# Two rows per block on POOL, a bias moved behind the masked scores, and two pieces placed singly, in a four-layer graph network

## The chip, the cores and the metric

The kernel runs on one core of one Trainium2 chip. The metric is the device time of one execution in microseconds (us); lower is better. The core's engines work side by side and meet only through semaphores: PE (TensorE: matmuls and transposes), DVE (VectorE), ACT (ScalarE), POOL (GpSimd) and SP (SyncE, which here issues all the DMAs).

## What is computed

Eight graphs of 2048 nodes with 128 features go through four layers, each of the form "x = layernorm(x + layer(x))". Layers 0, 2 and 3 multiply with a normalized adjacency matrix. Layer 1 is an attention whose scores are a sum over 128 features of relu(q + k), for every pair of nodes:

```python
x = _layernorm(x + _L0_gnn_ref(x, adj, W0, b0))     # (D^-1/2 (A+I) D^-1/2) x W0^T + b0
h = relu(q[:, None, :, :] + k[:, :, None, :])       # layer 1: q = x WQ, k = x WK
score = einsum('bijd,d->bij', h, p)
att = softmax(score + mask)                         # mask: -1e22 where adj <= 0
x = _layernorm(x + matmul(att, x))
x = _layernorm(x + _L2_gnn_ref(x, adj, W2, b2))     # like layer 0, with |A+I| for the degrees
x = _layernorm(x + _L3_gnn_ref(x, adj, W3, b3))     # like layer 0, without the I
```

Nearly all the work is in layer 1: 8 x 2048 x 2048 x 128 values of relu(q + k).

## The kernel before, in words

**Blocks and groups.** The kernel goes through 128 attention blocks: eight graphs (c) of 16 blocks (t). A block is 128 nodes i against all 2048 nodes j. It has 32 groups, and a group has four rows. One row is, for one node i, the array [128 features x 2048 nodes j] of relu(q + k). PE multiplies the four rows of a group with a window holding p's signs, and so adds the sums over the features to four lines of the scores in PSUM (`score_rows`, line 1269). The 32 groups of a block fill 128 lines of scores, in four banks of 512.

**Who makes the rows.** Of the 32 groups 20 are of kind D and 12 of kind A (2, 5, 7, 10, 13, 15, 18, 21, 23, 26, 29, 31). The rows of kind A are made by ACT (line 861), those of kind D by DVE as a max (line 1110). Each kind has a ring of two group buffers: group 3 is written where group 0 stood, group 4 where group 1 stood, and so on. Whoever writes a row waits until PE has used the group that stood there before (`rows_used`); PE waits for the rows (`rows_ready`). A few rows go elsewhere. POOL makes row 3 of group 1 (`POOL_ROW`, line 679) in each block that has a block before it, 127 in all, and row 3 of group 30 where a layer's sum is taken (`SUM_ROW`, line 691). DVE makes one or two of ACT's rows (line 1090, "lent") in blocks in which ACT has extra work.

**What else stands in a block.** Work is tied to places; a place is a group of a block, and every engine goes through the places in order. Behind row 0 of group 1, DVE takes the masked scores of the block before (line 1048): four banks, score + mask with a running maximum, each as soon as PE has filled the bank, then the maximum (line 1052). A bank is PE's again when its masked scores are read (`scores_read`). ACT takes the exponentials at place 5; PE transposes and multiplies the weights at places 6 to 23; DVE loads and makes the next mask at place 24 (line 1037) and normalizes the block's output at places 27 and 30, for which POOL computes 1/deviation (lines 668 and 670).

**Layer steps.** Layers 0, 2 and 3 of other graphs run in the gaps. A layer has four steps of 512 nodes; layer2 has its steps in blocks 2 to 5 of a pass, layer3 in 6 to 9, layer0 in 10 to 13. Blocks 14, 15, 0 and 1 have none. The first pass has only layer0 and the last only layer2 and layer3. There are 84 steps in the attention blocks; four more come before them and eight after them. A step multiplies 16 pieces of the adjacency with scaled nodes on PE (`add_piece`, line 1183, two matmul records each) at the places that `PIECES_AT` lists: pieces 3 to 5 ahead of group 0, 6 ahead of group 1, 8 and 9 ahead of group 10, 11 ahead of group 18, 12 to 15 ahead of group 23. SP goes through the same list and, at each piece's place, waits until the piece is used and loads the one four further on. At the same place numbers SP also issues the other loads, the next block's mask at place 19 (`MASK_LOAD_AT`) among them, in one queue. DVE adds the layer's bias at place 20 (`BIAS_AT`, line 966); the layer's sum comes at place 31, POOL's 1/deviation for it (lines 662 and 664) at place 1 of the next block, and the normalizing on DVE (line 997) at place 8.

**POOL's row before.** POOL waits for the first bank of the masked scores to be read, for q and k, and for the place in the ring:

```python
g, u = POOL_ROW                                     # (1, 3)
pool.wait_ge(scores_read, block_of(c, t) * CHUNKS + 1)
pool.wait_ge(rows_used["D"], n * N_OF["D"] + (RANK[g] + 1))
```

`rows_used["D"]` begins at 2 (the ring's length) and counts used groups, and RANK is a group's number among those of kind D. So group 1 (RANK 1) needs every D group of the block before to be used, and group 3 (RANK 2) needs group 0 of its own block to be used as well.

Of the kernel before, what the change touches and what calls it, by code (L numbers as in the profile page):

```python
# [30 lines left out]
def build(nc, x, adj, w0, b0, wq, wk, p, w2, b2, w3, b3, out):  # L31
    B, N, D = x.shape
    T = N // P
    CHUNKS = N // BANK
    PER = BANK // P
    STEPS = T // PER
# [26 lines left out]
    EVICT = {0: 4, 6: 9, 10: 13, 14: 17, 18: 22, 23: 27, 28: 31}  # L63
    SUM_UNIT = {0: 3, 6: 8, 10: 12, 14: 16, 18: 21, 23: 25, 28: 33}
    BLOCK = {"layer2": 2, "layer3": 6, "layer0": 10}
    PIECES_AT = {-4: [0, 1, 2], 0: [3, 4, 5], 1: [6], 4: [7], 10: [8, 9], 14: [10], 18: [11], 23: [12, 13, 14, 15]}
    SELF_AT, TURNED_AT, PROJECT_AT, SUM_AT, ROOT_AT, NORM_OUT_AT, STORE_AT = 18, 28, 28, 31, 33, 40, 41
    SCALE_AT = {"layer2": [-25, -20, -15, -10], "layer3": [-5, -3, -1, 11], "layer0": [-5, -3, -1, 16]}
    BIAS_AT, FIRST_LOAD_AT = 20, -8
    QK = {"turn": 46, "copy": 49, "q": 50, "q_out": 54, "k": 55, "q_store": 56, "q_split": 58, "k_out": 59,  # L70
          "q_high": 61, "k_store": 61, "q_pair_store": 62, "k_split": 76, "k_high": 78, "k_pair_store": 79}
    X1_AT, X2_AT, X0_AT = 28, 34, 45
# [9 lines left out]
    with ExitStack() as ctx:  # L82
# [3 lines left out]
        def sem(name):  # L86
            return ctx.enter_context(nc.semaphore(name))
# [120 lines left out]
        gs_ready = sem("gs_ready")  # L208
# [27 lines left out]
        scores_read = sem("scores_read")  # L236
# [12 lines left out]
        att_rstd_ready = sem("att_rstd_ready")  # L249
        att_output = sem("att_output")  # L250
        pool_row_ready = sem("pool_row_ready")
        lent_row_ready = sem("lent_row_ready")
        sum_begun = sem("sum_begun")
        pool_sum_row_ready = sem("pool_sum_row_ready")
# [9 lines left out]
        def masked_at(t):  # L264
            return (1, 1)


        POOL_ROW = (1, 3)

        def has_pool_row(c, t):  # L270
            return t > 0 or not one_of(c, FIRST)

        def pool_rows(c, t):
            return max(c * T + (T + t - 1), 0)


        SUM_ROW = (30, 3)
# [26 lines left out]
        OPENING, FIRST, LAST, CLOSING = -2, -1, B - 2, B - 1  # L304

        def one_of(c, *which):
            return c in which

        def block_of(c, t):
            return c * T + (T + t)  # L310

        def layer_of(c, name):
            if one_of(c, OPENING):
                return 0
            if one_of(c, CLOSING):
                return {"layer2": 3 * B - 2, "layer3": 3 * B - 1}[name]
            return c * 3 + {"layer2": 2, "layer3": 3, "layer0": 4}[name]
# [14 lines left out]
        def steps_at(c, place, at):  # L332
            return [(name, s) for name in side_layers(c) for s in range(STEPS) if place == start_of(name, s) + at]
# [316 lines left out]
        def _(pool):  # L650
# [18 lines left out]
                pool.wait_ge(att_variance_ready, m + 1)  # L669
                pool.tensor_tensor(att_rstd[:], att_var[:], minus_half[:, 0:1], ALU.pow).then_inc(att_rstd_ready, 1)  # L670

            def row(c, t):
                g, u = POOL_ROW
                n = block_of(c, t)
                pool.wait_ge(scores_read, block_of(c, t) * CHUNKS + 1)
                pool.wait_ge(q_pair_loaded, (c + 2) * 16)
                pool.wait_ge(k_loaded[t % 2], (c + 1) * (T // 2 * 32) + (t // 2 * 32 + 32))
                pool.wait_ge(rows_used["D"], n * N_OF["D"] + (RANK[g] + 1))
                pool.tensor_scalar(ring["D"][:, RANK[g] % RING * 4 + u, :], pairs_of(c + 1), 3.0e38,  # L679
                                   k_pair_cols[:, t % 2, QUAD * u + g:QUAD * u + g + 1], ALU.min, ALU.max) \  # L680
                    .then_inc(pool_row_ready, 1)
# [39 lines left out]
            def attention(c):  # L721
                for place in range(PLACES):
                    t, g = divmod(place, GROUPS)
                    if g == POOL_ROW[0] and has_pool_row(c, t):
                        row(c, t)
                    if g == SUM_ROW[0] and has_sum_row(c, t):
                        sum_row(c, t)
                    if g == NORM_AT and (t > 0 or not one_of(c, FIRST)):
                        att_root(c * T + (T + t - 1))
                    side(c, place)  # L730
# [150 lines left out]
        def _(dve):  # L881
# [79 lines left out]
                    .then_inc(gs_ready, 1)  # L961

            def add_bias(c, name, s):
                dve.wait_ge(gs_ready, layer_of(c, name) * STEPS + STEPS)
                tiles = slice(s * PER, (s + 1) * PER)
                nc.vector.tensor_tensor(gx[:, tiles, :], gx[:, tiles, :],
                                        bias[name][:].rearrange("p (a f) -> p a f", a=1).broadcast_to([P, PER, D]),
                                        ALU.add).then_inc(biased, 1)

            def sum_layer(c, name, s):  # L970
                n = step_of(c, name, s) + 1
# [46 lines left out]
            def side(c, place):  # L1018
                for name in side_layers(c):
                    for s in range(STEPS):  # L1020
                        if place == start_of(name, 0) + SCALE_AT[name][s]:
                            scale_nodes(c, name, s)
                for name, s in steps_at(c, place, BIAS_AT):
                    add_bias(c, name, s)
                for name, s in steps_at(c, place, SUM_AT):
                    sum_layer(c, name, s)
                for name, s in steps_at(c, place, NORM_OUT_AT):
                    norm_layer(c, name, s)
                if place == DEGREE_AT and not one_of(c, LAST, CLOSING):
                    degrees(c)  # L1030
                for i, what in enumerate(("q_split", "k_split")):
                    for s in qk_at(c, place, what):
                        split(c, s, i)
# [39 lines left out]
            def attention(c):  # L1073
                for place in range(PLACES):
                    t, g = divmod(place, GROUPS)
                    before = t > 0 or not one_of(c, FIRST)
                    n = block_of(c, t)
                    if before and g == NORM_AT:
                        norm_inputs(c * T + (T + t - 1), c + 1 if t > 0 else c, (t - 1) % T)
                    if before and g == OUTPUT_AT:  # L1080
                        att_out(c * T + (T + t - 1), (t - 1) % T)
                    if g == MASK_AT:
                        mask(n)
                    side(c, place)
                    if before and (g, 0) == masked_at(t):
                        masked_scores(n)
                    for h, u in lent_rows(c, t):
                        if h == g:
                            dve.wait_ge(rows_used["A"], n * N_OF["A"] + (RANK[g] + 1))
                            nc.vector.tensor_scalar(ring["A"][:, RANK[g] % RING * 4 + u, :], pairs_of(c + 1),  # L1090
                                                    k_pair_cols[:, t % 2, QUAD * u + g:QUAD * u + g + 1],
                                                    None, ALU.max).then_inc(lent_row_ready, 1)
                    if KIND[g] == "D":
                        if RANK[g] == 0:
                            if t == 0:
                                dve.wait_ge(q_pair_loaded, (c + 2) * 16)
                                if one_of(c, FIRST):
                                    dve.wait_ge(first_turned_stored, T * 16)
                                    dve.wait_ge(piece_used, STEPS * T + AHEAD)
                            dve.wait_ge(k_loaded[t % 2], (c + 1) * (T // 2 * 32) + (t // 2 * 32 + 32))  # L1100
                        dve.wait_ge(rows_used["D"], n * N_OF["D"] + (RANK[g] + 1))
                        for u in range(P // QUAD):
                            if before and u > 0 and (g, u) == masked_at(t):
                                masked_scores(n)
                            if (g, u) == POOL_ROW and has_pool_row(c, t):
                                continue
                            if (g, u) == SUM_ROW and has_sum_row(c, t):
                                continue

                            ins = nc.vector.tensor_scalar(ring["D"][:, RANK[g] % RING * 4 + u, :], pairs_of(c + 1),  # L1110
                                                          k_pair_cols[:, t % 2, QUAD * u + g:QUAD * u + g + 1],
                                                          None, ALU.max)
                        ins.then_inc(rows_ready["D"], 1)

            for u in range(UNITS):
# [15 lines left out]
        def _(pe):  # L1131
# [114 lines left out]

            def score_rows(c, t, g):
                kind, n = KIND[g], block_of(c, t)
                if g == POOL_ROW[0] and has_pool_row(c, t):
                    pe.wait_ge(pool_row_ready, pool_rows(c, t) + 1)  # L1250
                if g == SUM_ROW[0] and has_sum_row(c, t):
                    pe.wait_ge(pool_sum_row_ready, sum_rows(c, t) + 1)
                pe.wait_ge(rows_ready[kind], n * N_OF[kind] + (RANK[g] + 1))
# [3 lines left out]
                for cc in range(CHUNKS):  # L1257
                    if g == 0:
                        pe.wait_ge(scores_read, n * CHUNKS + (cc + 1))
                    for part in range(2 if kind == "D" or lent else 1):  # L1260
                        for u in range(P // QUAD):
# [3 lines left out]
                            row = ring[kind][:, RANK[g] % RING * 4 + u, :]  # L1265
# [71 lines left out]
```

## Time and profile before

| | us |
|---|---|
| median of 3 runs | 13880.72 |
| lowest and highest run | 13879.03, 13884.08 |
| span of the profiled execution | 13883.0 |
| DVE busy in it | 13327.1 (96%) |
| PE busy | 12956.7 (93%) |
| ACT busy | 12942.7 (93%) |
| POOL busy | 1095.3 (8%) |

The profiled execution is known by its span alone, from the first instruction to the last; it lies 2.3 us above the median of the runs. Busy time is the union of an engine's instructions. Matmuls are pipelined, so a busy PE need not be at its peak. In the rows below a line that merges several instructions gives the start of the first, the time to the end of the last, and their count.

### The profile page before, as it was taken

To read this page: it belongs to the slowest core of one execution; us is meant where nothing else is said; L and a number is where in the kernel's file an instruction comes from. 1 tells how busy PE (TensorE), PEld (TensorE's weight loads), DVE (VectorE), ACT (ScalarE), POOL (GpSimd) and SP (SyncE) were. 2 spreads that over 40 slices of the span, in tenths; PEclk is the share of its full clock that TensorE was granted. 3 is DMA by queue.
4 is the path that set the end of the run, shared out by engine and by line. 5 is a ranking of instruction groups with operands and counts; after the bars stand their busy time and mean duration, and the time that the engine had idled before them with its cause. 6 is when DMAs were issued, how large, how long until landed. Compare 5 with 4: busy or idle time off the path is not lost.

```text
span 13883.0 us, 318102 instructions
## 1 busy us (share of the span) xinstructions
PE 12956.7 (93%) x143877; PEld 5442.7 (39%) x143877; DVE 13327.1 (96%) x14041; ACT 12942.7 (93%) x8528; POOL 1095.3 (8%) x706
## 2 busy tenths in 40 slices
PE   7889989999899999999999998999989999899988
PEld 3333434443344333444334443344434444333333
DVE  7999999999999999999999999999999999999995
ACT  6999999999999999999999999999999999999994
POOL 0000000010000100010000100001100010000000
PEclk9999999999999999999999999999999999999999
DMA  4111112221122112221122211222112221011103
GB/s 144 52 46 49 50 58 84 89 63 44 61 90 90 59 37 74 86 87 56 44 72 86 84 59 37 77 87 84 59 36 82 84 80 58 32 49 52 43 12 111
DMA packets 680284, 918.70 MB, mean 66 GB/s; under 512 B 60432, under 2 KB 421904, under 8 KB 659472
## 3 DMA queue, kind: packets, MB, share of 16 engines
q1 hardware_dynamic: 678928, 898.35, 20.7%
q8 instruction: 1129, 18.50, 0.6%
q14 instruction: 227, 1.86, 0.0%
HBM read 705.23 MB, written 184.55 MB: 64 GB/s over the span
## 4 chain that ended last, share of the span: by engine, by line
DVE 56%; PE 34%; ACT 7%; issue 2%; DMA 1%; POOL 0%; SPq 0%; DVEq 0%; POOLq 0%; ACTq 0%
DVE big L1110 50%; PE score L1269 24%; ACT big L861 6%; PE acc L1183 5%; PE acc L1242 2%; PE turn L1154 2%; DVE att L1048 2%; DVE big L1090 1%; DVE gx L997 1%; DMA piece<-adj_turned 0%; DVE gx L976 0%; PE turn L1213 0%; DVE stats L984 0%; ACT q_pair L769 0%; DVE att L1037 0%
## 5 line engine op out<-in xcount | busy, mean ns | idle before, releaser
L1110 DVE TENSOR_SCALAR big<-q_pair,k_pair_cols 128x2048 f32<-128x2048 f32 x10029 | 12094.2, 1278 | 289.8 <-PE score L1269 272.4
L861 ACT ACTIVATE big<-q_f,k_cols 128x2048 f32<-128x2048 f32 x6060 | 11633.5, 1998 | 256.9 <-PE score L1269 247.5
L1269 PE MATMUL score<-big,unit_window 128*32 128x512 f16 x82592 | 5439.0, 394 | 750.3 <-DVE big L1110 716.7
L1269 PE MATMUL score<-big,sign_window 128*32 128x512 f32 x48480 | 5591.5, 595 | 69.2 <-ACT big L861 67.5
L1269 PEld LDWEIGHTS score<-big,unit_window 128*32 128x32 bf16 x82592 | 2308.1, 96 | 3952.0 <-DVE big L1110 1128.8
L1269 PEld LDWEIGHTS score<-big,sign_window 128*32 128x32 f32 x48480 | 1572.3, 110 | 3299.2 <-issue 2948.4
L1183 PE MATMUL acc<-piece,q_f 128*128 128x512 f32 x2944 | 1411.5, 602 | 18.1 <-DVE q_f L959 10.7
L668 POOL TENSOR_SCALAR att_var<-att_mom 128x1 f32<-128x1 f32 x128 | 73.4, 573 | 9809.0 <-DVE att_mom L1066 9809.0
L1183 PEld LDWEIGHTS acc<-piece,q_f 128*128 128x128 f32 x2944 | 503.1, 190 | 529.8 <-issue 470.2
L1242 PE MATMUL acc<-x,att_turned 128*128 128x128 f32 x4096 | 559.4, 280 | 0.0
L1242 PEld LDWEIGHTS acc<-x,att_turned 128*128 128x128 f32 x4096 | 504.1, 194 | 56.8 <-issue 56.8
L837 ACT ACTIVATE att_turned<-turn 128x512 f32<-128x512 f32 x512 | 299.6, 585 | 160.1 <-PE turn L1154 160.0
L769 ACT ACTIVATE q_pair<-turn 128x512 f32<-128x512 f32 x448 | 261.4, 584 | 146.7 <-PE turn L1154 146.6
L679 POOL TENSOR_SCALAR big<-q_pair,k_pair_cols 128x2048 f32<-128x2048 f32 x127 | 250.5, 1973 | 1436.5 <-DVE bank_max L1048 1436.5
L1154 PEld LDWEIGHTS turn<-ident,att 128*128 128x128 f32 x2048 | 220.3, 143 | 340.8 <-issue 335.8
L1154 PE MATMUL turn<-ident,att 128*128 128x128 f32 x2048 | 343.6, 291 | 3.8 <-ACT att L833 3.1
L1048 DVE CUSTOM_DVE_ANT_0 att<-score,att 128x512 f32<-128x512 f32 x512 | 323.1, 684 | 10.4 <-PE score L1269 10.3
L1154 PE MATMUL turn<-ident,q_pair 128*128 128x128 f32 x1920 | 296.7, 279 | 27.3 <-DMA q_pair<-in_adj_dram 20.3
L833 ACT ACTIVATE att<-att,neg_max 128x2048 f32<-128x2048 f32 x128 | 256.1, 2000 | 51.5 <-DVE neg_max L1052 51.5
L1154 PEld LDWEIGHTS turn<-ident,q_pair 128*128 128x128 f32 x1920 | 219.6, 142 | 122.8 <-issue 92.9
L691 POOL TENSOR_SCALAR big<-q_pair,k_pair_cols 128x2048 f32<-128x2048 f32 x84 | 165.6, 1971 | 1110.2 <-DVE gx L976 1110.2
L782 ACT ACTIVATE y_turned<-q_pair 128x1024 bf16<-128x1024 f32 x224 | 237.1, 1059 | 7.1
(95 smaller groups left out, 2876.3 us busy)
## 6 DMA issues: line engine op xcount, KB each, us to landing
piece<-adj_turned SPq DMA_DIRECT2D x1472, 256.0 KB, 2.7
att<-in_adj_dram SPq DMA_DIRECT2D x128, 1024.0 KB, 5.2
q_pair<-in_adj_dram SPq DMA_DIRECT2D x240, 512.0 KB, 4.5
adj_turned<-q_pair SPq DMA_DIRECT2D x224, 512.0 KB, 4.8
adj_turned<-big SPq DMA_DIRECT2D x16, 1024.0 KB, 13.5
q_f<-in_adj_dram SPq DMA_DIRECT2D x16, 512.0 KB, 5.4
gx<-in_x_dram SPq DMA_DIRECT2D x32, 256.0 KB, 4.0
q_kept<-q_pair SPq DMA_DIRECT2D x32, 256.0 KB, 3.7
```

Source lines behind the costliest of these rows:

```text
L679: pool.tensor_scalar(ring["D"][:, RANK[g] % RING * 4 + u, :], pairs_of(c + 1), 3.0e38, k_pair_cols[:, t % 2, QUAD * u + g:QUAD * u + g + 1 ...
L769: nc.scalar.activation(stage(c)[:, k * BANK:(k + 1) * BANK], turn[1][:], ACT.Copy).then_inc(turn_free[1], 1)
L782: nc.scalar.activation(unread, raw(c), ACT.Abs, accum_out=abs_part[:, u % 2, u // 2:u // 2 + 1]).then_inc(raw_abs_summed, 1)
L833: nc.scalar.activation(att[:], att[:], ACT.Exp, bias=neg_max[:], accum_out=row_sum[:]).then_inc(exp_ready, 1)
L837: nc.scalar.activation(att_turned[:, cc % 2, :], turn[0][:], ACT.Copy).then_inc(turn_free[0], 1)
L861: ins = nc.scalar.activation(ring["A"][:, RANK[g] % RING * 4 + u, :], q_of(c + 1), ACT.Relu, bias=k_cols[:, t % 2, QUAD * u + g:QUAD * u + ...
L1048: nc.vector.tensor_tensor_reduce(out=part, in0=score[:, cc, :], in1=part, scale=1.0, scalar=-3.0e38, op0=ALU.add, op1=ALU.max, accum_out=b ...
L1110: ins = nc.vector.tensor_scalar(ring["D"][:, RANK[g] % RING * 4 + u, :], pairs_of(c + 1), k_pair_cols[:, t % 2, QUAD * u + g:QUAD * u + g ...
L1154: ins = nc.tensor.transpose(turn[k][:, j * P:(j + 1) * P], src(j), ident[:])
L1183: nc.tensor.matmul(acc[1][:], scaled(c)[:, i, :], turned, start=(i == 0), stop=(i == T - 1)) \
L1242: ins = nc.tensor.matmul(acc[0][:, 0:D], att_turned[:, cc % 2, j * P:(j + 1) * P], x1[:, cc * PER + j, :], start=(cc == 0 and j == 0), sto ...
L1269: ins = nc.tensor.matmul(score[QUAD * u:QUAD * (u + 1), cc, :], (unit_window if pair else sign_window)[:, QUAD - 1 - g:2 * QUAD - 1 - g], ...
```

## The change

- POOL makes two rows per block in place of one: row 3 of group 1 and row 3 of group 3. DVE leaves both out.
- POOL's rows wait for a new semaphore, `window_open`, which DVE raises with the row that stands directly ahead of the masked scores. The waits for q, k and the ring stay.
- The layer's bias, in the attention blocks, is added by DVE directly behind the masked scores, in place 1 of the step's block, and not at place 20. It waits for its own step's scaling only. Before and after the attention blocks it goes with the other side work.
- Piece 8 goes to place 8 and piece 9 stays at place 10; piece 11 goes from place 18 to place 19.

```diff
-    PIECES_AT = {-4: [0, 1, 2], 0: [3, 4, 5], 1: [6], 4: [7], 10: [8, 9], 14: [10], 18: [11], 23: [12, 13, 14, 15]}
+    PIECES_AT = {-4: [0, 1, 2], 0: [3, 4, 5], 1: [6], 4: [7], 8: [8], 10: [9], 14: [10], 19: [11], 23: [12, 13, 14, 15]}
...
-    BIAS_AT, FIRST_LOAD_AT = 20, -8
+    BIAS_AT, FIRST_LOAD_AT = 1, -8
...
-        POOL_ROW = (1, 3)
+        POOL_ROWS = [(1, 3), (3, 3)]
...
-            def row(c, t):
-                g, u = POOL_ROW
+            def row(c, t, g, u):
                 n = block_of(c, t)
-                pool.wait_ge(scores_read, block_of(c, t) * CHUNKS + 1)
+                pool.wait_ge(window_open, n)
...
-                    if g == POOL_ROW[0] and has_pool_row(c, t):
-                        row(c, t)
+                    if g == POOL_ROWS[0][0] and has_pool_row(c, t):
+                        for at in POOL_ROWS:
+                            row(c, t, *at)
...
             def add_bias(c, name, s):
-                dve.wait_ge(gs_ready, layer_of(c, name) * STEPS + STEPS)
+                dve.wait_ge(gs_ready, layer_of(c, name) * STEPS + s + 1)
...
                         for u in range(P // QUAD):
-                            if before and u > 0 and (g, u) == masked_at(t):
-                                masked_scores(n)
-                            if (g, u) == POOL_ROW and has_pool_row(c, t):
+                            if (g, u) == masked_at(t):
+                                if before:
+                                    masked_scores(n)
+                                biases(c, place)
+                            if (g, u) in POOL_ROWS and has_pool_row(c, t):
                                 continue
...
+                            if before and (g, u + 1) == masked_at(t):
+                                ins.then_inc(window_open, 1)
...
-                if g == POOL_ROW[0] and has_pool_row(c, t):
-                    pe.wait_ge(pool_row_ready, pool_rows(c, t) + 1)
+                if g in [h for h, _ in POOL_ROWS] and has_pool_row(c, t):
+                    pe.wait_ge(pool_row_ready, pool_rows(c, t) + pool_rows_before(g) + 1)
```

## Rows read from the trace of the kernel before

**Rows 1.** The page: span, and busy time of each engine (share of the span).

```profile
span 13883.0 us, 318102 instructions
...
PE 12956.7 (93%) x143877; PEld 5442.7 (39%) x143877; DVE 13327.1 (96%) x14041; ACT 12942.7 (93%) x8528; POOL 1095.3 (8%) x706
```

**Rows 2.** Groups by line: count | busy, mean ns | idle before, releaser.

```profile
L1110 DVE TENSOR_SCALAR big<-q_pair,k_pair_cols 128x2048 f32<-128x2048 f32 x10029 | 12094.2, 1278 | 289.8 <-PE score L1269 272.4 <-DMA q_pair<-q_pair_kept 11.4
...
L679 POOL TENSOR_SCALAR big<-q_pair,k_pair_cols 128x2048 f32<-128x2048 f32 x127 | 250.5, 1973 | 1436.5 <-DVE bank_max L1048 1436.5
...
L691 POOL TENSOR_SCALAR big<-q_pair,k_pair_cols 128x2048 f32<-128x2048 f32 x84 | 165.6, 1971 | 1110.2 <-DVE gx L976 1110.2
```

**Rows 3.** Chain of waits, a layer2 step's block (5681 to 5788): start, us, what.

```profile
5686.48 14.44 DVE big L1110 x12
...
5715.49 1.72 PE acc L1183 x4
```

**Rows 4.** Chain of waits, a layer0 step's block (6432 to 6538).

```profile
6434.41 16.75 DVE big L1110 x14
...
6493.52 12.44 PE score L1269 x160
```

**Rows 5.** Timeline of a block without a step: start, us, engine, line, operation.

```profile
5157.71 0.68 DVE L1048 CUSTOM_DVE_ANT_0 att<-score,att 128x512 f32<-128x512 f32 x1
...
5158.51 1.98 POOL L679 TENSOR_SCALAR big<-q_pair,k_pair_cols 128x2048 f32<-128x2048 f32 x1 [17.67 <-DVE bank_max L1048]
...
5158.99 2.02 PE L1269 MATMUL score<-big,unit_window 128*32 128x512 f16 x32
...
5160.34 6.06 DVE L1110 TENSOR_SCALAR big<-q_pair,k_pair_cols 128x2048 f32<-128x2048 f32 x5
```

**Rows 6.** Timeline, the layer2 step's block of rows 3.

```profile
5681.29 0.68 DVE L1048 CUSTOM_DVE_ANT_0 att<-score,att 128x512 f32<-128x512 f32 x1
...
5684.40 2.04 PE L1269 MATMUL score<-big,unit_window 128*32 128x512 f16 x32
```

**Rows 7.** Lines 668 and 670 on POOL: duration in ns, min/median/max.

```profile
L668 POOL TENSOR_SCALAR att_var<-att_mom x128: 222/229/1181, 376.2 to 13715.2; 128x1 f32<-128x1 f32 x128
...
L670 POOL TENSOR_TENSOR att_rstd<-att_var,minus_half x128: 567/2234/2277, 377.5 to 13715.5; 128x1 f32<-128x1 f32 x128
```

**Rows 8.** Timeline, DVE rows beside both POOL operations of rows 7.

```profile
5137.15 9.62 DVE L1110 TENSOR_SCALAR big<-q_pair,k_pair_cols 128x2048 f32<-128x2048 f32 x8
5137.33 1.15 POOL L668 TENSOR_SCALAR att_var<-att_mom 128x1 f32<-128x1 f32 x1 [76.44 <-DVE att_mom L1066]
5138.56 2.27 POOL L670 TENSOR_TENSOR att_rstd<-att_var,minus_half 128x1 f32<-128x1 f32 x1
```

**Rows 9.** Chain of waits, a layer3 step's block of the last pass.

```profile
12848.13 0.60 DVE gx L966
```

**Rows 10.** Timelines of ACT and PE, the block of rows 3, places 9 to 14.

```profile
5715.59 0.60 ACT L769 ACTIVATE q_pair<-turn 128x512 f32<-128x512 f32 x1 [1.10 <-PE turn L1154]
...
5718.46 7.69 ACT L861 ACTIVATE big<-q_f,k_cols 128x2048 f32<-128x2048 f32 x4
...
5711.57 2.01 PE L1269 MATMUL score<-big,unit_window 128*32 128x512 f16 x32 [1.70 <-DVE big L1110]
...
5724.31 1.07 PE L1269 MATMUL score<-big,sign_window 128*32 128x512 f32 x8
```

**Rows 11.** Timeline, SP, PE and DVE, the block of rows 3, places 19 to 27.

```profile
5743.81 0.43 SPq L611 DMA_DIRECT2D att<-in_adj_dram  x1
...
5749.02 2.01 PE L1269 MATMUL score<-big,unit_window 128*32 128x512 f16 x32 [0.22 <-DVE big L1110]
...
5753.66 1.22 DVE L1037 TENSOR_SCALAR att<-att 128x2048 f32<-128x2048 f32 x1
...
5766.65 2.48 DVE L1110 TENSOR_SCALAR big<-q_pair,k_pair_cols 128x2048 f32<-128x2048 f32 x2 [1.20 <-PE score L1269]
```

**Rows 12.** The page: the mask's DMA, count, size, median us to landing.

```profile
att<-in_adj_dram SPq DMA_DIRECT2D x128, 1024.0 KB, 5.2
```

More of the change, by code:

```diff
@@ L251, in build @@
         pool_row_ready = sem("pool_row_ready")
+        window_open = sem("window_open")
         lent_row_ready = sem("lent_row_ready")
@@ L273, in pool_rows, with pool_rows_before @@
         def pool_rows(c, t):
-            return max(c * T + (T + t - 1), 0)
+            return max(c * T + (T + t - 1), 0) * len(POOL_ROWS)
+        def pool_rows_before(g):
+            return sum(h < g for h, _ in POOL_ROWS)
         SUM_ROW = (30, 3)
@@ L968, in add_bias, with biases @@
                                         ALU.add).then_inc(biased, 1)
+            def biases(c, place):
+                for name, s in steps_at(c, place, BIAS_AT):
+                    add_bias(c, name, s)
             def sum_layer(c, name, s):
@@ L1022, in side @@
                             scale_nodes(c, name, s)
-                for name, s in steps_at(c, place, BIAS_AT):
-                    add_bias(c, name, s)
+                if one_of(c, OPENING, CLOSING):
+                    biases(c, place)
                 for name, s in steps_at(c, place, SUM_AT):
@@ L1084, in attention @@
                     side(c, place)
-                    if before and (g, 0) == masked_at(t):
-                        masked_scores(n)
                     for h, u in lent_rows(c, t):
@@ L1102, in attention @@
                         for u in range(P // QUAD):
-                            if before and u > 0 and (g, u) == masked_at(t):
-                                masked_scores(n)
-                            if (g, u) == POOL_ROW and has_pool_row(c, t):
+                            if (g, u) == masked_at(t):
+                                if before:
+                                    masked_scores(n)
+                                biases(c, place)
+                            if (g, u) in POOL_ROWS and has_pool_row(c, t):
                                 continue
```

## The prediction

> **What bounds the kernel now.** I read the page's busy times first: DVE is busy 13327.1 of 13883.0 us, PE 12956.7, ACT 12942.7 [rows 1]. The reader is to see that three engines are nearly full, so that a microsecond taken from one is worth something only where that engine's work ends last. The costliest groups come next: DVE makes 10029 rows, idle only 289.8 us before them, 272.4 of it for PE; POOL makes 127 rows behind the masked scores, of 1973 ns, and 84 beside a layer's sum [rows 2]. So 127 blocks have a first POOL row, 84 of them carry a layer step, 43 don't.
>
> Then the chain of waits, block by block. In a block without a step it stays on DVE. In a step block it runs on DVE from the masked scores to group 9, then on PE through the side work of places 10 to 23, and comes back to DVE behind group 24 [rows 3, 4]. So what DVE does between the masked scores and group 9 is on the path everywhere, and this is where the change takes a row out, puts a bias in, and starts a second POOL row.
>
> The timeline of one block without a step shows the window. The masked scores begin at 5157.71 and DVE's next row at 5160.34, 2.63 us later; POOL's row runs 5158.51 to 5160.48, so it fits, with 0.14 us beside the next DVE row; PE ends group 0 at 5161.01, 3.3 us after the masked scores began [rows 5].
>
> **The change, part by part.**
>
> *A row less on DVE.* A DVE row in an unbroken run costs 16.75/14 = 1.196 us [rows 4]. Row (3,3) goes to POOL in 127 blocks: -1.196 us each.
>
> *POOL's first row starts earlier*, at about 0.2 us into the window in place of 0.8 (the signal now comes from the row ahead, not from the first bank). Nobody is waiting: group 1 needs DVE's rows (1,1) and (1,2), which come 2 x 1.196 us behind the window's end. Worth nothing.
>
> *POOL's second row does not start there.* Row (3,3) goes into the half of the ring that group 0 has just used, so POOL must wait until PE has used group 0, and PE can't use group 0's last bank before the last masked score is read. That is 3.3 us into the block [rows 5]; in a step block, where PE has three pieces ahead of group 0, 5684.40 + 2.04 - 5681.29 = 5.15 us [rows 6]. The window closes at 2.63 us, with the bias (0.61 us in a run) at 3.24. So the second row always runs beside ordinary DVE rows, and the bias covers nothing of it.
>
> *What that collision costs* is not shown in this trace: no POOL row overlaps a DVE row by more than the 0.14 us. The nearest rows are POOL's small operations. One that takes 229 ns (median) takes 1.15 us when it meets a DVE row, and ends when that row ends [rows 7, 8]. The second small operation takes 0.57 us at its shortest and 2.27 us beside rows [rows 7, 8]. So POOL is kept out while a DVE row runs, and gets in when one ends. The other way round, the eight DVE rows beside these two operations took 9.62 us, (9.62 - 1.28)/7 = 1.19 each: DVE lost nothing [rows 8]. Lower bound of what a DVE row loses to POOL's row: 0. Upper bound: the 1.97 us of a whole POOL row. I take 1.97 less the 0.23 that a POOL operation on one element takes in all, 1.74 us: a row of 2048 elements is a stream, like the DVE rows that keep POOL out from start to end, and unlike operations on one to four elements, which can slip into the 0.1 us between two rows. The net on DVE is 1.74 - 1.196 = **+0.54 us a block**.
>
> The Trainium skill ("SBUF — State Buffer", section "Who interferes with whom") speaks against the change more strongly: it says that DVE and GpSimd share a pair of ports as an exclusive lock, taken for the whole instruction, and the later one is fully blocked. By that rule, the trace agrees for POOL behind DVE and not for DVE behind POOL's small operations, which ran 2.27 us and cost DVE nothing [rows 8]. By that rule the loss is the whole 1.97 us, and the sum below is 127 x 0.23 = 29 us higher.
>
> *What waits behind POOL's second row.* POOL runs in order. In step blocks the two operations that make a layer's 1/deviation stood right behind the first row; now they stand behind the second, which ends at about 7.4 us, and like two others [rows 8] they may take 1.2 and 2.3 us: done at about 11 us. DVE wants them at place 8, behind 12 rows that begin at 5686.48 and last 14.44 us, thus 19.6 us in [rows 3]. Covered by 8 us. PE wants the second row for group 3, DVE's part of which is ready at about 11 us. Covered by 3.6.
>
> *The bias* (84 in the attention blocks) goes from place 20 to behind the masked scores: 0.61 us onto the path ahead of group 9. In six passes' blocks 3 to 8 (36 blocks) part is covered: DVE's row (3,0) waited there for PE's group 0 until 5686.48, 5.19 us in [rows 3]; with the bias it comes at 2.63 + 0.61 + 2 x 1.196 = 5.63, so +0.44. What its leaving place 20 gives back depends on who is late at group 20. In the shown block PE had stood idle 0.22 us there [rows 11], so 0.22; in the layer0 blocks (28) the chain is on PE all the way from group 9 to 24, so 0 [rows 4]; in the last pass (8) the bias itself is on the chain, so 0.60 [rows 9].
>
> *Two pieces stand singly.* Two pieces take PE 1.72 us on the chain at place 10 [rows 3]: 0.86 each. Piece 8 goes ahead of group 8, where PE later waits 1.70 us for group 9 [rows 10], so it leaves the chain: -0.86 where PE is the later one afterwards. In the 36 blocks it is not: PE takes group 13 at 5724.31, and ACT's rows for it end at 5718.46 + 2 x 1.90 + 2.00 = 5724.26, ACT having waited for PE's transposes of place 10, which stand ahead of the pieces [rows 10]. There it is worth 0.05. Piece 11 passes from before group 18 to behind it: the same PE work ahead of group 20, 0.
>
> *SP's queue.* The load of the next mask stands in SP's queue behind the load that waits for piece 11, issued at 5743.81 [rows 11]. It is now issued about 3.4 us later (group 18's scores come first), lands 5.2 us (median) after that, at 5752.4 [rows 12]; DVE masks at 5753.66, and behind that still waits 1.20 us for PE [rows 11]. I take 0; if landings took 3 us longer they would use up both covers and cost 0.5 us in each of 36 blocks, 18 us in all.
>
> **The sum.** 43 blocks without a step: 43 x 0.54 = 23. The 36: 0.54 + 0.44 - 0.05 - 0.22 = 0.71, 26 us. Layer0, 28: 0.54 + 0.61 - 0.86 = 0.29, 8 us. The other 20 (block 2, where PE is later still and hides the bias; block 9; the last pass, 0.54 + 0.61 - 0.86 - 0.60 = -0.31): -2 us together. In all +55 us, on a profiled span of 13883.0, which lies 2.3 above the median of the runs; **13936 us** against the median 13880.7, +0.4%. Each 0.1 us of DVE's loss per POOL row moves this by 12.7 us; with a loss of 1.31 us the change is worth nothing.
>
> **Rivals.**
> *A, faster: POOL's row slips through.* If a POOL row is let in piecemeal between DVE rows as the small operations are, DVE loses nothing: -127 x 1.196 = -152, bias +16 in the 36 and +17 in layer0, piece 8 -24: about 13740. For it: the 9.62 us of eight rows [rows 8]. Against it: small operations were kept out for whole rows, and a stream can't fit into 0.1 us. It decides below a loss of 1.1 us.
> *B, no change:* the loss lies between 1.1 and 1.5 us, since DVE restarts before POOL's recorded end, as the 0.14 us show [rows 5]: 13855 to 13908.
> *C, much slower: POOL is kept out* until DVE stops by itself. DVE then goes on to row (6,0), which waits for group 3: ten rows in the path of 12.0 us, less one, behind 2.63 gives 13.4 us; POOL's 1.97 and PE's group of 2.0 follow, 17.4 us in place of 14.6: +2.8 x 127, about 14235. Against it: the small operations got in at the first row's end.
>
> **How the numbers follow.** My forecast (loss 1.5 to 1.97 us, 13905 to 13975 as its own range): 0.58. A 0.19, B 0.15, C 0.08. 0.2%, 28 us, is about what a measurement of this kernel can tell from no change. Faster: A and a little of B, 0.22. Same: most of B and the low end of mine, 0.17. Slower: 0.61. The range takes in mine with the mask's 18 us, B and most of A: 13745 to 13990.
>
> **What would show it.** In the changed profile: POOL's second row recorded as starting 3 to 5 us behind the start of the masked scores and lasting longer than 1.97 us (it waits for a DVE row's end); one step per block between two DVE rows of about 2.9 us in place of 1.2; DVE's rows 127 fewer by count, its busy time lower by about 150 us and its idle time higher by over 200. Wrong if the steps between DVE rows stay at 1.2 us beside POOL's row (A), or PE waits for POOL at group 3 (C); if the loss is there and the time is still lower, PE and ACT hid more than I allow.

## The result, and the profile after

The changed kernel ran in 13961.83 us (median of 4 runs, 13944.07 to 13971.93) beside 13882.4 us for the kernel before: ratio 1.0055, 95% interval 1.0041 to 1.0068, 79 us slower where 55 had been forecast. Timed again among the experiments it ran in 13937.56 us (median of 5, 13934.54 to 13949.95; ratio 1.0040, 1.0028 to 1.0053), 55 us slower. Both intervals lie clear of 1. Why one kernel gives two such medians is taken up in the last experiments, and is settled only in part.

The page of the changed kernel, span and busy times, then two of its costliest groups (they answer to [rows 1, 2]):

```profile
span 13960.4 us, 318483 instructions
PE 13014.6 (93%) x143877; PEld 5416.3 (39%) x143877; DVE 13386.6 (96%) x13914; ACT 12940.9 (93%) x8528; POOL 1558.0 (11%) x833
...
L1118 DVE TENSOR_SCALAR big<-q_pair,k_pair_cols 128x2048 f32<-128x2048 f32 x9902 | 12147.6, 1300 | 304.5 <-PE score L1279 290.7
...
L682 POOL TENSOR_SCALAR big<-q_pair,k_pair_cols 128x2048 f32<-128x2048 f32 x254 | 693.7, 2731 | 1672.3 <-DVE big L1118 1359.5
```

DVE makes 10029 - 9902 = 127 rows fewer and yet is 59.5 us busier than in [rows 1], at nearly the same idle time (13960.4 - 13386.6 = 573.8 us, before 555.9). So the loss is not recorded as waiting. It is inside instructions, and the two lines' sources show where: minimum, median and maximum of the durations in ns.

```profile
L1118 DVE TENSOR_SCALAR big<-q_pair,k_pair_cols x9902: 1249/1279/3008, 187.2 to 13767.5; 128x2048 f32<-128x2048 f32 x199
...
L682 POOL TENSOR_SCALAR big<-q_pair,k_pair_cols x254: 1967/2102/4151, 292.6 to 13678.2; 128x2048 f32<-128x2048 f32 x127
```

The median DVE row is what it was; some last 3.0 us. POOL's rows reach 4.15 us. The timeline of a block without a step (masked scores from 5185.69; it answers to [rows 5]) shows one such pair:

```profile
5185.69 0.68 DVE L1056 CUSTOM_DVE_ANT_0 att<-score,att 128x512 f32<-128x512 f32 x1
5185.89 1.97 POOL L682 TENSOR_SCALAR big<-q_pair,k_pair_cols 128x2048 f32<-128x2048 f32 x1 [17.07 <-DVE big L1118]
...
5188.33 8.89 DVE L1118 TENSOR_SCALAR big<-q_pair,k_pair_cols 128x2048 f32<-128x2048 f32 x6
...
5189.13 3.43 POOL L682 TENSOR_SCALAR big<-q_pair,k_pair_cols 128x2048 f32<-128x2048 f32 x1 [1.27 <-PE score L1279]
...
5190.95 3.58 PE L1279 MATMUL score<-big,unit_window 128*32 128x512 f16 x32 [2.04 <-DVE big L1118]
```

and, from a narrower window of DVE's timeline of the same block, the third of these six rows:

```profile
5190.72 2.92 DVE L1118 TENSOR_SCALAR big<-q_pair,k_pair_cols 128x2048 f32<-128x2048 f32 x1
```

POOL's first row now starts 0.20 us into the window. The second is recorded from 5189.13 on, 3.44 us behind the masked scores' start, is kept out until the second of the running DVE rows has ended, and is over at 5192.56. The DVE row that starts at 5190.72 is then held: the next one starts at 5193.56, 2.84 us later in place of 1.196, so DVE loses 1.64 us. In the records of all 127 blocks exactly one DVE row is so long, 2.9 us in 107 of them and 3.0 us in 20.

To see where the 77.5 us between the two profiled spans arise I took the starts of the masked scores from the records, block by block, and subtracted one kernel's spacing from the other's (sums in us; the experiments in the last three columns come below):

| blocks | forecast | after | row alone | bias alone | pieces alone |
|---|---|---|---|---|---|
| 43 without a step | +23 | +37.2 | +37.4 | -7.3 | -1.9 |
| 36 (blocks 3 to 8 of six passes) | +26 | +23.3 | +19.5 | +0.9 | +1.2 |
| 28 with layer0 | +8 | +16.4 | +17.8 | +21.6 | -12.8 |
| other 20 | -2 | -4.0 | +4.8 | -1.1 | -17.4 |
| ahead of and behind the blocks | 0 | +4.6 | -1.5 | +1.3 | +3.0 |
| span | +55 | +77.5 | +78.0 | +15.4 | -27.9 |

Each column is one execution of each kernel; blocks that an edit doesn't touch still give up to 7 us in a sum, so smaller differences are not read.

### The profile page after: what moved, and what is told of

Same layout as the page of the kernel before. It is cut to its first block, busy times and chain, and to the rows that moved or that the text cites. A ratio compares the mean times of both kernels' runs of the same rounds, so it can differ in the third digit from the quotient of the medians.

```text
span 13960.4 us, 318483 instructions
## 1 busy us (share of the span) xinstructions
PE 13014.6 (93%) x143877; PEld 5416.3 (39%) x143877; DVE 13386.6 (96%) x13914; ACT 12940.9 (93%) x8528; POOL 1558.0 (11%) x833
## 4 chain that ended last, share of the span: by engine, by line
DVE 58%; PE 29%; ACT 9%; issue 2%; DMA 1%; POOL 0%; SPq 0%; DVEq 0%; POOLq 0%; ACTq 0%
DVE big L1118 51%; PE score L1279 21%; ACT big L865 8%; PE acc L1193 4%; PE acc L1252 2%; DVE att L1056 2%; PE turn L1164 2%; DVE gx L984 1%; DVE gx L1005 1%; DMA piece<-adj_turned 1%; ACT q_pair L773 0%; DVE stats L992 0%; DVE big L1096 0%; PE acc L1199 0%; DVE att L1045 0%
## 5 line engine op out<-in xcount | busy, mean ns | idle before, releaser
L1193 PE MATMUL acc<-piece,q_f 128*128 128x512 f32 x2944 | 1443.7, 609 | 22.5 <-DMA piece<-adj_turned 21.1
L682 POOL TENSOR_SCALAR big<-q_pair,k_pair_cols 128x2048 f32<-128x2048 f32 x254 | 693.7, 2731 | 1672.3 <-DVE big L1118 1359.5
L694 POOL TENSOR_SCALAR big<-q_pair,k_pair_cols 128x2048 f32<-128x2048 f32 x84 | 165.3, 1968 | 1068.6 <-DVE gx L984 1068.6
```

The lines of the kernel that those rows point to most:

```text
L1193: nc.tensor.matmul(acc[1][:], scaled(c)[:, i, :], turned, start=(i == 0), stop=(i == T - 1)) \
```

## The experiments

**The parts one by one.** Four kernels: POOL's two rows without the other edits; the row (3,3) made by nobody (the kernel leaves it out, and PE multiplies what the ring still holds there); the bias moved, alone; the pieces moved, alone.

```diff
 # row alone: the changed kernel with the old PIECES_AT, and the bias at BIAS_AT = 20 with its old wait
 # no row: the kernel before, and in DVE's loop
-                            if (g, u) == POOL_ROW and has_pool_row(c, t):
+                            if (g, u) in (POOL_ROW, (3, 3)) and has_pool_row(c, t):
                                 continue
 # bias alone: the kernel before with BIAS_AT = 1, biases() behind masked_scores, the wait for its own step
 # pieces alone: the kernel before with the new PIECES_AT
```

> Two POOL rows per block as in the changed kernel; the bias and the pieces stay where they were. Theory 1 (each POOL row that meets a stream of DVE rows holds one DVE row back by 1.65 us, and only 1.196 us of DVE row is saved): +0.45 us in each of 127 blocks on the path, +58 us. Rival (the POOL row is nearly free and the loss of the changed kernel comes from the bias and the pieces): a gain, -60 to -150 us. By the Trainium skill's rule of a lock for the whole instruction (SBUF - State Buffer, Who interferes with whom) the loss per row would be 1.97 us and the sum +98 us.

Measured: 13958.41 us, ratio 1.0050 (1.0038 to 1.0063), +75.5 us.

> The kernel before, with row (3,3) of 127 blocks made by nobody: PE multiplies what stands in the ring there, so the scores of those nodes are not the reference's. This shows what the DVE row is worth on the path. Theory 1: -1.196 us per block less what PE and ACT hold back, -110 to -152 us; the difference to the run with two POOL rows is then the collision alone, 127 x 1.65 = 210 us less the same cover. Rival (rows at this place are not on the path): -40 us or less, and the difference to the run with two POOL rows below 100 us.

Measured: 13750.95 us, ratio 0.9905 (0.9891 to 0.9918), -132 us.

> The kernel before with the layer's bias moved behind the masked scores, one POOL row as before. By the prediction's terms: 36 blocks x (0.44 - 0.22) = +8, layer0 28 x 0.61 = +17, last pass 0: +25 us. Rival (the bias is the main cause of the loss): +50 us or more. Rival (it only changes places with idle time): 0.

Measured: 13903.93 us, ratio 1.0014 (1.0005 to 1.0024), +21 us.

> The kernel before with pieces 8 and 11 placed singly. By the prediction's terms: layer0 28 x -0.86 = -24, last pass 8 x -0.86 = -7, the 36 blocks -2: -33 us. Rival (the later mask load makes DVE wait, and the steps behind the last block are 5.7 us longer, as the changed kernel's trace shows): between 0 and +25 us.

Measured: 13852.4 us, ratio 0.9978 (0.9969 to 0.9987), -30.5 us.

The row is nearly the whole loss, the bias a small one, the pieces a gain; added, the three give 66 us, between the two medians of the changed kernel (79 and 55). With the row made by nobody 132 us come back, 1.04 us a block; with POOL making it, 207.5 us more are spent, 207.5/127 = 1.63 us a block. That is what the collision costs in time, as a mean: by the spacings of the masked scores, in one profiled execution of each, a block pays 1.80 us without a step (the held rows of group 1, shown below, included), 1.73 in the 36, 2.04 in layer0 and 0.76 in the other 20. The row itself, made by nobody, is worth 0.93, 1.19, 1.40 and 0.52 us there. The groups of DVE's rows give the collision by busy time, first of the row alone, then of no row, with equal counts:

```profile
L1116 DVE TENSOR_SCALAR big<-q_pair,k_pair_cols 128x2048 f32<-128x2048 f32 x9902 | 12159.1, 1301 | 304.9 <-PE score L1277 288.1 <-DMA q_pair<-q_pair_kept 11.2
```

```profile
L1110 DVE TENSOR_SCALAR big<-q_pair,k_pair_cols 128x2048 f32<-128x2048 f32 x9902 | 11948.3, 1281 | 308.2 <-PE score L1269 290.8 <-DMA q_pair<-q_pair_kept 11.5
```

(12159.1 - 11948.3)/127 = 1.66 us.

**The same row, early.** Row (1,2) goes to POOL in place of (3,3): its place in the ring is free when the window opens, so POOL makes its two rows back to back, and PE waits for both ahead of group 1. Neither bias nor pieces are moved.

```diff
-        POOL_ROWS = [(1, 3), (3, 3)]
+        POOL_ROWS = [(1, 3), (1, 2)]
```

> POOL's two rows are (1,3) and (1,2), both of group 1, whose half of the ring is free when the masked scores begin; so POOL can make them back to back from 0.2 us on. Bias and pieces as before. Theory 1: the second row starts at 2.2 us with no DVE row in the way, takes 1.97 us, and holds DVE's next row from 2.63 to 3.8 or 3.9 us: a loss of about 1.2 us, as much as the DVE row saves, so within 15 us of the kernel before, and about 60 us faster than two rows of which the second waits for group 0. Rival (what counts is the number of POOL rows, not when they start): +75 us, like the run with rows (1,3) and (3,3).

Measured: 13892.86 us, ratio 1.0007 (0.9998 to 1.0016), +11 us, an interval that takes in no change. Timelines of POOL and of DVE in a block without a step (window from 5154.45):

```profile
5154.64 3.93 POOL L682 TENSOR_SCALAR big<-q_pair,k_pair_cols 128x2048 f32<-128x2048 f32 x2 [17.07 <-DVE big L1116]
```

```profile
5157.08 2.57 DVE L1116 TENSOR_SCALAR big<-q_pair,k_pair_cols 128x2048 f32<-128x2048 f32 x1
```

POOL's second row ends at 5158.57, so 1.49 us of it lie beside the DVE row, which is held: 2.57 us in place of 1.28. The masked scores last what they did (the next DVE row starts 2.63 us behind their start, as before), so the part that lies in the window is free and the part outside is paid.

**Half of the late row.** POOL makes columns 0 to 1023 of row (3,3), DVE the rest; neither bias nor pieces are moved.

```diff
+        CUT = 1024
...
+                mine = CUT if (g, u) == POOL_ROWS[1] else N
+                pool.tensor_scalar(ring["D"][:, RANK[g] % RING * 4 + u, 0:mine], pairs_of(c + 1)[:, 0:mine], 3.0e38,
...
+                            left = CUT if (g, u) == POOL_ROWS[1] and has_pool_row(c, t) else 0
+                            ins = nc.vector.tensor_scalar(ring["D"][:, RANK[g] % RING * 4 + u, left:N], pairs_of(c + 1)[:, left:N],
```

> As the run with rows (1,3) and (3,3), but POOL makes only the first 1024 columns of (3,3) and DVE the other 1024. Theory 1 (POOL keeps DVE out as long as its stream runs): a held DVE row of about 2.1 us in place of 2.9, a loss of 0.8 to 0.9 us; the half row saves DVE 0.53 us; +0.3 us per block, +30 to +42 us. Rival (a fixed price for each meeting, whatever the length): a held row of 2.9 us as before, 1.65 - 0.53 = +1.1 us per block, +140 us.

Measured: 13934.88 us, ratio 1.0038 (1.0025 to 1.0051), +53 us, more than the expected 30 to 42 and far from a fixed price. The price goes with the columns. DVE's half rows and its longest row, by groups (shapes apart) and by the line's durations:

```profile
L1119 DVE TENSOR_SCALAR big<-q_pair,k_pair_cols 128x1024 f32<-128x1024 f32 x127 | 94.2, 742 | 0.0
```

```profile
L1119 DVE TENSOR_SCALAR big<-q_pair,k_pair_cols x10029: 736/1279/2160, 188.9 to 13748.9; 128x2048 f32<-128x2048 f32 x196, 128x1024 f32<-128x1024 f32 x1
```

A held row lasts up to 2.16 us in place of 1.28, and DVE as a whole is 13365.6 us busy, 38.5 more than before, though it saves 127 x (1.278 - 0.742) = 68: (38.5 + 68)/127 = 0.84 us a block, half of 1.66. By the spacings the change costs 0.30 to 0.34 us a block, as expected, except in layer0, where it costs 0.82; why there wasn't tried.

**The bias in the collision.** The early rows, with the bias behind the masked scores (one run).

> POOL's rows (1,3) and (1,2) back to back from the window's start, and the bias directly behind the masked scores, so that the bias meets POOL's second row. Theory 1 with the rule that a DVE operation of two inputs is kept out too (as POOL was beside such an operation in the trace of before): the bias is recorded with 1.8 to 2.0 us in place of 0.68. Rival (only rows are kept out, the bias runs beside POOL's row): the bias keeps its 0.68 us and covers 0.6 us of POOL's row.

Measured: 13916.79 us, +35 us. The bias's line in the early rows without this edit and with it, then the timelines of POOL and DVE in a step block, window from 5690.08:

```profile
L970 DVE TENSOR_TENSOR gx<-gx,bias_layer x96: 676/684/695, 84.3 to 13869.2; 128x512 f32<-128x512 f32 x96
```

```profile
L970 DVE TENSOR_TENSOR gx<-gx,bias_layer x96: 657/2012/2032, 84.3 to 13891.2; 128x512 f32<-128x512 f32 x96
```

```profile
5690.27 3.92 POOL L682 TENSOR_SCALAR big<-q_pair,k_pair_cols 128x2048 f32<-128x2048 f32 x2 [6.08 <-DVE big L1118]
```

```profile
5692.72 2.01 DVE L970 TENSOR_TENSOR gx<-gx,bias_layer 128x512 f32<-128x512 f32 x1
5694.65 6.06 DVE L1118 TENSOR_SCALAR big<-q_pair,k_pair_cols 128x2048 f32<-128x2048 f32 x5
```

The bias is not something that DVE can do while POOL writes its row: it takes 2.01 us in place of 0.68 and ends 0.54 us behind POOL's row (5694.19); the five rows behind it are undisturbed (6.06 us). In 84 of the 96 additions it is so long. The wait has only changed its victim.

**What fits.** The early rows with POOL taking 512 columns of (1,2), and the two pieces singly; the bias stays at place 20 (CUT = 512, else as above).

> What theory 1 points to: POOL makes row (1,3) and then the first 512 columns of row (1,2), begun when the masked scores begin, so that the second ends at about 2.8 us, with the window (2.63); DVE makes the other 1536 columns, 0.27 us less. Pieces 8 and 11 singly, bias as before. Theory 1: 127 x -0.27 = -34 us less the cover of PE and ACT, and the pieces' -30: 13820 to 13840. Rival (two POOL operations cost DVE something even inside the window): no better than the pieces alone, 13850.

Measured: 13829.61 us, ratio 0.9962 (0.9950 to 0.9975), 52 us faster than the kernel before, where the pieces alone gave 30.5. POOL's timeline of a block without a step (window from 5137.84), then DVE's:

```profile
5138.03 2.67 POOL L684 TENSOR_SCALAR big<-q_pair,k_pair_cols 128x2048 f32<-128x2048 f32 x2 [17.07 <-DVE big L1119]
```

```profile
5140.47 1.31 DVE L1119 TENSOR_SCALAR big<-q_pair,k_pair_cols 128x2048 f32<-128x2048 f32 x1
```

POOL ends at 5140.70, 0.23 us into DVE's next row, which isn't held (1.31 us). DVE's row of 1536 columns takes 1.013 us in place of 1.281, 34 us in all, of which 52 - 30.5, about 22, arrive:

```profile
L1119 DVE TENSOR_SCALAR big<-q_pair,k_pair_cols 128x1536 f32<-128x1536 f32 x127 | 128.6, 1013 | 0.0
```

**Which row is held.** In the first profile 13 of the 43 blocks without a step grew by 1.99 us on average, the other 30 by 0.38. The 13 are those in which POOL got in one DVE row earlier. Here the chain of waits of one of them, the masked scores from 6895.34:

```profile
6897.89 0.16 DVE neg_max L1060
6898.05 4.12 DVE big L1118 x2
6902.16 0.14 issue
6902.30 9.92 PE score L1279 x78
6912.22 0.02 issue
6912.24 13.06 DVE big L1118 x11
```

The held row is DVE's second behind the window, group 1's last. PE begins group 1 at 6902.30, 6.96 us behind the masked scores' start (5.26 in the block shown above, where the third row is held and the chain stays on DVE), and DVE then waits for PE at 6912.24. The list of those who waited for POOL's rows has these blocks too, first before the change, then after it (us, times):

```profile
  PEld score L1269: 75.2, 30
```

```profile
  PEld score L1279: 55.0, 13
```

All of these waits of PE stand ahead of group 1. The 13 last 4.2 us each, the 30 before 2.5; the 13 are the blocks named above, one for one. That they are put down to POOL is a matter of the view: PE needs POOL's first row there, long done, and its second ends during the wait, which DVE's held row ends. The test lets POOL start its second row only when DVE has written group 1:

```diff
+                if (g, u) == POOL_ROWS[1]:
+                    pool.wait_ge(rows_ready["D"], n * N_OF["D"] + RANK[g])
```

> The changed kernel, but POOL's second row also waits until DVE has written group 1's rows, that is about 5.1 us behind the start of the masked scores in a block without a step and 5.7 in a step block, so that the row that DVE holds for POOL is one of group 3. T1 (in 13 of the 43 blocks without a step POOL got in behind the row (1,1), the held row was group 1's last, PE came to group 1 1.7 us late and stayed late, so these blocks grew by 1.99 us on average and the other 30 by 0.38): the 13 cases become like the 30, 13 x 1.6 = 21 us less, about 13941; no held DVE row of group 1 in the trace. T2 (which of the rows is held makes no difference, the excess over the forecast is spread over bias and closing steps): 13955 to 13968, as the changed kernel. T3 (a held row of group 3 makes PE late at group 3 instead): above 13968.

Measured: 13936.64 us (five runs, 13934.70 to 13939.51), ratio 1.0039 (1.0025 to 1.0052). No held row of group 1 is left, and no wait of PE is put down to POOL's two rows.

> The changed kernel itself, beside the others on the same chip, for the width of its runs: 13944 to 13972, median about 13962, by every theory.

Measured: 13937.56 us (13934.54 to 13949.95). The expectation of 13962 was wrong, and beside this second timing the later row is not faster by its median: only the profiles tell the two apart.

The chain of the later row in the block that was shown above (masked scores from 6884.24) stays on DVE:

```profile
6886.80 0.16 DVE neg_max L1062
6886.96 25.83 DVE big L1120 x21
```

Three profiled executions can be set side by side (the row alone, without the pieces' gain, had 11 such blocks and as many waits of PE ahead of group 1):

| | blocks without a step in which group 1's row was held | span, us |
|---|---|---|
| changed kernel, first profile | 13 | 13960.4 |
| changed kernel, second profile | 3 | 13948.1 |
| later row | 0 | 13934.8 |

In the later row's profile all 43 blocks grew by 0.37 us on average (16.0 us), in the second profile of the changed kernel by 25.8 us in all, its three such blocks by 3.18 each. So the price of a block depends on which row end lets POOL in, and that differs from one execution of the same kernel to the next. It is shown for these profiled executions; that the runs without a profile between 13934 and 13972 differ for the same reason is argued from these and not shown. Two rivals remain. The kernel before, which has no second POOL row, itself ran from 13875.5 us at a mean granted clock of 0.990 of full speed to 13891.5 at 0.988, and the row alone from 13938.7 at 0.989 to 13962.8 at 0.987, so part of the spread may go with the clock; not all of it, since 0.990 stands beside 13961.4 in the first timing of the changed kernel and beside 13937.6 in the second. And the two timings need not come from one chip; but the row alone spread over 24 us on one.

## Why the prediction was right, and where its terms were off

**The mechanism was the forecast one.** POOL's second row is recorded from 3.4 to 6.7 us behind the masked scores' start (mean 4.6; 3 to 5 were forecast), is kept out until a DVE row ends, then keeps DVE out. The loss of a DVE row, taken as 1.74 us, measured 1.63 (times), 1.64 (timeline) and 1.66 (busy time). The row saved was worth 1.04 us a block in time, taken as 1.196. Net in the blocks without a step in which group 1 isn't held 0.37 to 0.38, taken as 0.54; the row made by nobody was worth 0.93 there, so the collision cost 1.30 of the 1.65 that DVE loses, and part of both terms is covered. The prediction let small operations slip into "the 0.1 us between two rows"; the records show no such gap (a row lasts 1.28 us and the next starts after 1.196), and how those operations got through isn't shown.

**What the sum lacked.** Its step on what waits behind POOL's second row looked at group 3, whose row it is, and found 3.6 us of cover; indeed no wait of PE at group 3 is put down to it. It did not look at group 1, whose last DVE row can be the one held. That cost 13 x 1.6 = 21 us in the first profile, about as much as this profile lies above the forecast (22.5), and 0 in the later row; the other terms' errors add up to nearly nothing, which is luck. The step of "about 2.9 us" between two DVE rows was right (2.84); on which of the rows it falls was left out.

**The Trainium skill's rule** ("SBUF — State Buffer", section "Who interferes with whom"), that of a GpSimd operation and a DVE operation in a 2-port perf mode the later one is blocked for the whole instruction, would have given a loss of 1.97 us and 13965 us. The prediction left the condition out, and no record here names the mode of DVE's rows. The first median, 13961.8, seems to bear the rule out. The measured loss, 1.63 to 1.66 us, and the 13936.6 of the later row do not: of what the first profile has more, 21 us come from the held rows of group 1. Nor does the earlier one always win: POOL, ready while one row ran, let another row start ahead of it in 107 of 127 blocks.

**Rivals.** A (POOL slips through) fell: the steps are 2.84 us, not 1.2. B (loss of 1.1 to 1.5) fell narrowly, by 0.13 us; on the path of the blocks without a step its size was right (1.30). C (POOL kept out for a whole run of rows) fell: it got in at the first or second row end.

**The bias.** 25 us were forecast (0.22 in each of the 36, 0.61 in layer0); alone it cost 21. In the 36 blocks it cost 0.02, so either its leaving place 20 gave back nearly all of the 0.44 or the 0.44 was never paid, which no run tells apart; in layer0 0.77.

**The pieces.** Alone they were worth 30.5 us, by the terms 33, but at other places: layer0 0.46 a block in place of 0.86, the last pass's step blocks 1.11 in place of 0.86, block 9 1.44 where nothing was forecast. Why piece 8 leaves the chain only by half in layer0 wasn't tried.

**Together.** 0.65 in the 36 (0.71 forecast) and 0.59 in layer0 (16.4/28; 0.29 forecast) err in opposite directions. That the second median meets the forecast to 2 us is in part such a balance: the row's net was 7 us too dear in the blocks without a step, layer0 8 us too cheap. Both are near the 7 us below which differences are not read, though layer0 gave 16.4 to 17.5 us in all three profiles of the last table.

**Costs taken as nothing.** POOL's first row starting earlier: nobody waited. The two 1/deviation operations: done at 5725.90 in a step block, wanted by DVE at 5734.22, a cover of 8.3 us where 8 were forecast:

```profile
5722.35 1.20 POOL L666 TENSOR_SCALAR var_eps<-moments 128x4 f32<-128x4 f32 x1
5723.64 2.26 POOL L668 TENSOR_TENSOR rstd<-var_eps,minus_half 128x4 f32<-128x4 f32 x1
```

The mask's load: from the list of waits, 2.8 us in five of 128 blocks, where 18 us was the bound.

```profile
DVE att L1045 <- DMA att<-in_adj_dram: 2.8, 5, 1.3
```

**What would show it.** The prediction said that DVE's busy time would fall by about 150 us and its idle time rise by over 200. Busy rose by 59.5, idle by 17.9: the wait is recorded inside the held row (127 x (1.66 - 1.196) = 59). Who looks for this collision in the list of waits finds only its trace at PE, the 13 waits ahead of group 1. The start of this document says that the engines meet only through semaphores; DVE and POOL here meet without one.

## What to carry to other kernels

Here POOL's stream cost DVE nothing while DVE did what doesn't collide with it (the window of the masked scores), and cost it time beside rows and beside the bias. So first work out when the second engine's buffer comes free, then give it as many columns as fit into what is left of such a window. Look at the maximum duration of an instruction as well as at its waits, since an instruction that another engine keeps out can be recorded as a longer one. When a stall can fall on one of several instructions, price each of them by who waits for it, and repeat the profile before a difference of 20 us is explained.

## What the runs showed of the hardware that was not expected

- A DVE row kept out by a POOL row is recorded as running: 2.9 to 3.0 us in place of 1.28.
- The loss (1.63 to 1.66 us) is less than POOL's own 1.97: the held row ended 1.08 us behind POOL's recorded end (5193.64 and 5192.56), less than the 1.28 of a row, so part of the held row is made ahead of that end. The 1.08 us is the same in all 127 blocks (1.08 to 1.09). The loss goes with the columns: 0.84 us for 1024. An overlap of 0.23 us with the end of a POOL operation cost 0.03 us.
- POOL, when ready while DVE runs rows, got in behind the second row end in 107 blocks of the first profile and behind the first in 20; in a second profile of the same kernel in 117 and 10 (in 5 of the 117 POOL was ready within 0.01 us of a further row's end). What decides it stays open: a start 0.48 us ahead of a row's end came out both ways.
- DVE's addition of two tensors is held by a POOL row as well: 2.01 us in place of 0.68. The prediction had not thought of it; the expectation of that run had.
